# An attention kernel's PSUM banks and the order of work per position: three score banks, one bank for turned maxima and mix

### Which function is being tuned?

```python
# per core: x is (512, 128)
def _L0_ffn_ref(inputs, ew, act_w, We, be, Wq, Wk, Wv, Wo, ln_g, ln_b):   # 6 cells, 8 heads of 16
    nodes = {-1: inputs}; lind = 0
    for c in range(6):
        nsrc = min(c + 1, 5); snode = c - nsrc
        eq, ek, ev = (lind + nsrc - 1, lind, lind + nsrc // 2)
        in_q, in_k, in_v = (c - 1, snode, snode + nsrc // 2)
        q = ew[c, 0] * (nodes[in_q] @ We[eq] + be[eq])
        k = ew[c, 1] * (nodes[in_k] @ We[ek] + be[ek])
        v = ew[c, 2] * (nodes[in_v] @ We[ev] + be[ev])
        o = _mha(q, k, v, Wq[c], Wk[c], Wv[c], Wo[c])    # softmax over all 512 keys
        nodes[c] = act_w[c] * o + q
        lind += nsrc
    return _layernorm(nodes[5], ln_g, ln_b)
x = x + 0.5 * ffn(_layernorm(x))
x = x + attention(_layernorm(x))          # causal, 16 heads of 64, rotary
x = x + 0.5 * ffn(_layernorm(x))
```

### What was edited?

The scores get a third bank, and the turned maxima move into the mix's bank, in other columns. Turning now waits until the last mix has been read, and a mix until the last turned maxima have been placed. The copy of the maxima takes the 4 rows in use, not 32. In even positions the turn comes after both scores, and a mix, where there is one, before the second shifted score; in odd positions the turn comes ahead of the first shifted score and the jobs of the first place move behind the first score. ScalarE, VectorE and GpSimd orders follow, and some jobs move by a place. The diff, cut at "...":

```diff
 Q_AT = 12
 
 K_AT = 6
-V_AT = 2
+V_AT = 3
 
 OUT_AT = 2
 SUM_AT = 10
 
-FOLD_AT = 1
+FOLD_AT = 0
 Q1_AT = 0
-Q1_STEP = 4
+Q1_STEP = 6
...
         for c in range(1, CELLS):
             fold_at = FOLD_AT + 3 * (SLOTS * (c - 1) + EXP_LAG) if c > 1 else 1
             at(fold_at, "fold", c)
-            at(fold_at + 2, "fold_node", c)
+            at(fold_at + 3, "fold_node", c)
...
-        SCORE_BANKS = 2
-        score_bank, shifted_bank, mix_bank, neg_bank, project_bank, work_bank = (
-            bank("score", SCORE_BANKS), bank("shifted", 2), bank("mix"), bank("neg"), bank("project"), bank("work"))
+        SCORE_BANKS = 3
+        score_bank, shifted_bank, mix_bank, project_bank, work_bank = (
+            bank("score", SCORE_BANKS), bank("shifted", 2), bank("mix"), bank("project"), bank("work"))
+        neg_bank = mix_bank
 
         neg_turn = neg_bank[:, 0, 0:RB]
-        neg_rows = neg_bank[SHIFT_AT:ROWS, 0, 0:RB]
-        mix_out = mix_bank[:, 0, 0:RB]
+        neg_rows = neg_bank[SHIFT_AT:SHIFT_AT + SHIFT_ROWS, 0, 0:RB]
+        mix_out = mix_bank[:, 0, 2 * RB:3 * RB]
         work = work_bank[:, 0, 0:RB]
         project = project_bank[:, 0, :]
-        out_banks = [score_bank[:, 0, :], score_bank[:, 1, :], project_bank[:, 0, :], neg_bank[:, 0, :]]
+        out_banks = [score_bank[:, 0, :], score_bank[:, 1, :], project_bank[:, 0, :], score_bank[:, 2, :]]
...
         @block.tensor
         def _(pe):
             read = {}
+            turned_slots = [0]
...
                 pe.wait_ge(neg_split, n + 1)
                 wait(pe, neg_placed, n)
+                if "mix" in read:
+                    pe.wait_ge(*read["mix"])
+                turned_slots[0] = n + 1
                 pe.matmul(neg_turn, neg_parts[n % 4], sh.ident_h[:, :], start=True, stop=True).then_inc(neg_turned, 1)
...
                 c = g // GROUPS // R
                 pe.wait_ge(exp_done, 2 * GROUP_SLOTS * (g + 1))
                 pe.wait_ge(v_ready, c + 1)
-                wait(pe, mixed_ready, g)
+                claim("mix", mixed_ready, g + 1)
+                wait(pe, neg_placed, turned_slots[0])
...
-            spare = mix_bank[:, 0, :]
+            spare = shifted_bank[:, 1, :]
...
             for p in range(POSITIONS):
-                for j in jobs[p][0]:
-                    job(*j)
                 if p % 2 == 0:
+                    for j in jobs[p][0]:
+                        job(*j)
                     if 0 <= p - EXP_LAG < N:
                         shifted(p - EXP_LAG, 0)
                     if p < N:
                         scores(p, 0)
                     if p < EXP_LAG:
                         fill(pe, sh, spare, FILL_SCORE)
-                    if 0 <= p - TURN_LAG < N:
-                        turn(p - TURN_LAG)
                     if p < N:
                         scores(p, 1)
                     if p < EXP_LAG:
                         fill(pe, sh, spare, FILL_SCORE)
+                    if 0 <= p - TURN_LAG < N:
+                        turn(p - TURN_LAG)
                     for j in jobs[p][1]:
                         job(*j)
+                    for g in mixes[p]:
+                        mix(g)
                     if 0 <= p - EXP_LAG < N:
                         shifted(p - EXP_LAG, 1)
-                    for g in mixes[p]:
-                        mix(g)
                     for j in jobs[p][2]:
                         job(*j)
                 else:
                         scores(p, 0)
                     if p < EXP_LAG:
                         fill(pe, sh, spare, FILL_SCORE)
+                    for j in jobs[p][0]:
+                        job(*j)
+                    if 0 <= p - TURN_LAG < N:
+                        turn(p - TURN_LAG)
                     if 0 <= p - EXP_LAG < N:
                         shifted(p - EXP_LAG, 0)
-                    if 0 <= p - TURN_LAG < N:
-                        turn(p - TURN_LAG)
                     if p < N:
...
-                act.activation(queries[t % R][SHIFT_AT:ROWS, s * HU:(s + 1) * HU, :],
-                               neg_rows.unsqueeze(1).broadcast_to([ROWS - SHIFT_AT, HU, RB]), ACT.Copy)\
+                act.activation(queries[t % R][SHIFT_AT:SHIFT_AT + SHIFT_ROWS, s * HU:(s + 1) * HU, :],
+                               neg_rows.unsqueeze(1).broadcast_to([SHIFT_ROWS, HU, RB]), ACT.Copy)\
                     .then_inc(neg_placed, 1)
...
         @block.scalar
...
             for p in range(POSITIONS):
-                for j in jobs[p][0]:
-                    job(*j)
-                if 0 <= p - EXP_LAG < N:
-                    exp(p - EXP_LAG, 0)
                 if p % 2 == 0:
+                    for j in jobs[p][0]:
+                        job(*j)
+                    if 0 <= p - EXP_LAG < N:
+                        exp(p - EXP_LAG, 0)
                     if 0 <= p - TURN_LAG < N:
                         place_neg(p - TURN_LAG)
                     for j in jobs[p][1]:
                         job(*j)
+                    for j in jobs[p][2]:
+                        job(*j)
+                    for g in mixes[p]:
+                        mixed_out(g)
+                    if 0 <= p - EXP_LAG < N:
+                        exp(p - EXP_LAG, 1)
                 else:
-                    for j in jobs[p][1]:
-                        job(*j)
                     if 0 <= p - TURN_LAG < N:
                         place_neg(p - TURN_LAG)
-                if 0 <= p - EXP_LAG < N:
-                    exp(p - EXP_LAG, 1)
-                for g in mixes[p]:
-                    mixed_out(g)
-                for j in jobs[p][2]:
-                    job(*j)
+                    for j in jobs[p][0]:
+                        job(*j)
+                    for j in jobs[p][1]:
+                        job(*j)
+                    if 0 <= p - EXP_LAG < N:
+                        exp(p - EXP_LAG, 0)
+                    if 0 <= p - EXP_LAG < N:
+                        exp(p - EXP_LAG, 1)
+                    for g in mixes[p]:
+                        mixed_out(g)
+                    for j in jobs[p][2]:
+                        job(*j)
...
         @block.vector
...
                         job(*j)
                     if p < N:
                         maxima(p, 0)
+                    for j in jobs[p][1]:
+                        job(*j)
+                    for j in jobs[p][2]:
+                        job(*j)
                     if p < N:
                         maxima(p, 1)
                 else:
                     if p < N:
                         maxima(p, 0)
+                    for j in jobs[p][0]:
+                        job(*j)
+                    for j in jobs[p][1]:
+                        job(*j)
                     if p < N:
                         maxima(p, 1)
-                    for j in jobs[p][0]:
-                        job(*j)
-                for j in jobs[p][1]:
-                    job(*j)
-                for j in jobs[p][2]:
-                    job(*j)
+                    for j in jobs[p][2]:
+                        job(*j)
 
         @block.gpsimd
         def _(pool):
             offset_x()
             for p in range(POSITIONS):
                 if p % 2 == 0:
+                    for j in jobs[p][1]:
+                        job(*j)
+                    for j in jobs[p][2]:
+                        job(*j)
                     for j in jobs[p][0]:
                         job(*j)
+                    if p < N:
+                        split(p)
+                else:
                     if p < N:
                         split(p)
                     for j in jobs[p][2]:
                         job(*j)
                     for j in jobs[p][1]:
                         job(*j)
-                else:
-                    if p < N:
-                        split(p)
                     for j in jobs[p][0]:
-                        job(*j)
-                    for j in jobs[p][1]:
-                        job(*j)
-                    for j in jobs[p][2]:
                         job(*j)
```

More of the change, by code:

```diff
@@ L667, in _ @@
                         job(*j)
-                else:
+                    for j in jobs[p][2]:
[4 more added lines that the diff above has]
+                        exp(p - EXP_LAG, 1)
+                else:
+                    if 0 <= p - TURN_LAG < N:
+                        place_neg(p - TURN_LAG)
+                    for j in jobs[p][0]:
+                        job(*j)
                     for j in jobs[p][1]:
                         job(*j)
-                    if 0 <= p - TURN_LAG < N:
-                        place_neg(p - TURN_LAG)
-                if 0 <= p - EXP_LAG < N:
-                    exp(p - EXP_LAG, 1)
-                for g in mixes[p]:
-                    mixed_out(g)
-                for j in jobs[p][2]:
-                    job(*j)
+                    if 0 <= p - EXP_LAG < N:
[6 more added lines that the diff above has]
+                        job(*j)
```

### Where does the old version spend its time?

One profiled execution on the slowest core, in us unless ns is written; L12 is line 12 of the kernel. 1 busy time (PEld: TensorE's weight loads), 2 busy tenths in 40 slices (PEclk: granted clock), 3 DMA queues, 4 the chain that ended last, 5 costly groups with the idle time before them and its releaser, 6 DMA issues. The chain is left out here.

```text
span 621.9 us, 22344 instructions; the slowest of 8 cores (612.3 to 621.9 us)
## 1 busy us (share of the span) xinstructions
PE 557.7 (90%) x6626; PEld 387.4 (62%) x6626; DVE 412.2 (66%) x898; ACT 454.4 (73%) x1052; POOL 192.3 (31%) x554
## 2 busy tenths in 40 slices
PE   5799979999999998796999888899889999999994
PEld 3467757777777766334555654466667677767663
DVE  4377756777767764648887852377657767677763
ACT  2267668989899988364557654188879999899884
POOL 6242232423324221055344200242422424243210
PEclk9789998999999999998999999899999999999997
DMA  4635450221514110011111000541411503141100
GB/s 94 83 82 107 160 137 18 51 54 28 77 25 76 23 29 2 2 51 44 45 35 48 21 2 1 76 79 26 72 24 26 77 21 78 29 79 29 24 6 19
DMA packets 57041, 30.44 MB, mean 49 GB/s; under 512 B 43744, under 2 KB 54112, under 8 KB 56800
## 3 DMA queue, kind: packets, MB, share of 16 engines
q1 hardware_dynamic: 55200, 28.62, 22.9%
q10 hardware_dynamic: 1728, 0.39, 0.7%
HBM read 6.18 MB, written 0.26 MB: 10 GB/s over the span
## 5 line engine op out<-in xcount | busy, mean ns | idle before, releaser
L688 DVE TENSOR_REDUCE ffn_neg_max<-ffn_score 128x1 f32<-128x512 f32 x384 | 247.8, 686 | 104.7 <-PE ffn_score L424 103.6
L595 ACT ACTIVATE ffn_probs<-ffn_shifted 128x512 f32<-128x512 f32 x384 | 228.9, 596 | 16.8 <-PE ffn_shifted L440 11.4
L440 PE MATMUL ffn_shifted<-queries,keys 128*128 128x128 bf16 x1536 | 148.7, 219 | 2.8 <-ACT queries L603 2.5
L424 PE MATMUL ffn_score<-keys,queries 96*128 96x512 bf16 x384 | 138.8, 384 | 13.6 <-DVE ffn_neg_max L688 8.7
L440 PEld LDWEIGHTS ffn_shifted<-queries,keys 128*128 128x128 bf16 x1536 | 106.5, 97 | 41.5 <-issue 18.4
L830 POOL TENSOR_TENSOR neg_parts<-ffn_neg_max,zero 128x2 bf16<-128x2 f32 x192 | 37.4, 195 | 253.4 <-DVE ffn_neg_max L688 250.6
L453 PE MATMUL ffn_mix<-ffn_probs,values 128*32 128x128 f32 x3072 | 104.6, 277 | 2.9 <-ACT ffn_mixed L610 1.2
L453 PEld LDWEIGHTS ffn_mix<-ffn_probs,values 128*32 128x32 f32 x3072 | 80.0, 110 | 15.1 <-issue 9.0
L603 ACT ACTIVATE queries<-ffn_neg 32x256 bf16<-32x256 f32 x192 | 72.4, 377 | 5.7 <-PE ffn_neg L431 0.8
L424 PEld LDWEIGHTS ffn_score<-keys,queries 96*128 96x128 bf16 x384 | 37.8, 98 | 35.3 <-issue 22.9
L833 POOL TENSOR_TENSOR neg_parts<-ffn_neg_max,neg_parts 128x2 bf16<-128x2 f32 x192 | 37.4, 195 | 27.6 <-POOL neg_parts L830 0.4
(11 more groups left out here) (152 smaller groups left out, 745.3 us busy)
## 6 DMA issues: line engine op xcount, KB each, us to landing
keys<-ffn_k_parts SPq DMA_DIRECT2D x72, 128.0 KB, 4.1
queries<-ffn_q_parts SPq DMA_DIRECT2D x276, 32.0 KB, 2.0
fold_given<-in_cells SPq DMA_DIRECT2D x6, 513.5 KB, 5.4
aw_weights<-in_attention_weights SPq DMA_DIRECT2D x1, 2048.0 KB, 10.7
a_q_swap<-a_q_raw SPq DMA_DIRECT2D x28, 64.0 KB, 2.0
a_k_swap<-a_k_raw SPq DMA_DIRECT2D x28, 64.0 KB, 2.0
aw_tables<-in_rope SPq DMA_DIRECT2D x1, 512.0 KB, 11.6
queries<-ffn_q_parts ACTq DMA_DIRECT2D x12, 32.0 KB, 5.2
```

The source lines that it names most:

```text
L424: pe.matmul(score_bank[:, item % SCORE_BANKS, :], queries[t % R][0:TERM_ROWS, h, q * P:(q + 1) * P], keys[c % 2][0:TERM_ROWS, h, :], start ...
L440: mm = pe.matmul(shifted_bank[:, k, at * RB:(at + 1) * RB], keys[t // R % 2][:, h, j * P:(j + 1) * P], queries[t % R][:, h, :], start=True ...
L595: act.activation(probs[g % CHAIN][:, h, j:j + count, :].rearrange("p j q -> p (j q)"), shifted_bank[:, k, :], ACT.Exp).then_inc(exp_done, 1)
L688: dve.tensor_reduce(neg_max[n % 4][:, k:k + 1], score_bank[:, item % SCORE_BANKS, :], AX.X, ALU.max, negate=True).then_inc(max_done, 1)
```

### How fast was the old version?

| | |
|---|---|
| time, median of 3 | 625.28 us |
| the profiled execution | 623.46 us |
| its span, slowest core (cores 612.3 to 621.9) | 621.9 us |
| TensorE matmul busy | 557.7 us (90%) |
| ScalarE busy | 454.4 us (73%) |
| VectorE busy | 412.2 us (66%) |
| GpSimd busy | 192.3 us (31%) |

### What was expected?

TensorE and ScalarE share the limit, ScalarE taken as the tighter. Sum: 625.3 - 4 (scores) - 4 (value copy) + 10.5 (heads) = about 628 us; predicted 627 us, range 611 to 641.

### Faster or slower?

The edit hardly moved the run time (+0.49%).

The changed kernel takes 627.12 us, median of ten runs, against 624.88 us for ten of the kernel before; the ratio is 1.0049 (95% interval 1.0028 to 1.0071). That is half a per cent slower, 3 us. The profiled execution took 626.03 us with a span of 624.5 us; its cores lie between 620.5 and 624.5 us. The slowest core sets the time; the mean of the eight spans rose more, from 616.9 to 622.7 us in the two profiled executions.

What follows compares the result with a forecast made beforehand.

Steps and rivals of the forecast that it cites:

- the mix's wait for a copy costs nothing to 3 us: Bank shared by mix and maxima: mix waits for a copy ScalarE does first in the position, put at nothing to 3 us.
- of TensorE's 13.6 us ahead of scores I count 4 us: Scores wait for the maximum three items back, not two; about 4 us gained, since ScalarE is usually behind anyway.
- 219 ns less cover for the heads in 48 stages, 10.5 us: ScalarE's odd positions: copy of maxima, not an exponential, covers the wait for turned heads; 219 ns less each, 10.5 us added.
- ScalarE is the tighter one: Both feed-forward halves: ScalarE, busy 36.6 of 40 us almost back to back, limits more tightly than TensorE.
- the value copy gains 4 us: Value copy moves to an odd position behind the copy of maxima; 4 us gained for both halves.
- the copy of the maxima keeps its length on 4 partitions instead of 32: ScalarE's copy of maxima drops from 32 to 4 partitions but keeps 256 elements, so it gets no shorter.
- The reading that mixes all fall on odd positions: All mixes fall on odd positions, so the new place between the two shifted scores, only in even positions, stays empty.
- The forecast's other side: TensorE's hidden score-bank waits cause ScalarE's 3.4 us idle in 40; half gone, about 17 us faster; over 2% faster: 0.17.
- TensorE's 39.3 busy us of 40: TensorE's busy time in steady feed-forward stretches, which the prediction took as partly pipeline tails.

### Why the time came out as forecast, and the reasons did not

The change made the kernel half a per cent slower: 627.12 us against 624.88, ratio 1.0049 (1.0028 to 1.0071). The forecast was 627 us and no change that matters. The number and the direction hold, but by luck. The forecast took 4 us off for a third score bank, 4 off for a better place of the value copy, and added 10.5 for a longer wait of ScalarE for the turned heads. None of the three was right as a price. The forecast had no term for the wait ahead of turning the maxima, which makes up for most of what the scores gained, and it did not see that either half of the change alone costs 44 us or more.

**Where the time went.** TensorE's idle time ahead of scores fell from 13.6 to 3.8 us. Ahead of turning the maxima it rose from 0.0 to 7.8 us, of which 4.8 end with ScalarE's copy of the previous ones and 0.5 with its copy of the last mix. Ahead of mixes it rose from 2.9 to 4.4. As a whole it stayed: 64.2 us before and 64.0 after on the slowest core. The slowest core's 2.6 us more of span stand in TensorE's busy time (557.7 to 560.5 us).

**The main cause.** The third score bank removes waits for maxima, and the new place of turning, late in even positions and early in odd ones, brings about as much waiting for the copy between two turnings. The new orders are what keeps the shared bank's own wait small, and they need the third bank. With only the banks changed (a third for scores, mix and turned maxima in one) and every order kept, the kernel took 705.8 us, 13.0% more than before. With only the orders changed, it took 7.1% more, about 669 us. Together: 0.5% more. Two mechanisms tie them:

- Sharing a bank makes the mix wait until ScalarE has copied the turned maxima. In the old order that copy came late in the position, behind an exponential and the heads; TensorE idled 75.7 us ahead of its mixes (2.9 us before). Moving that one copy to the head of ScalarE's odd positions, and nothing else, cut the idle time to 17.7 us and the kernel from 705.8 to 650.1 us. The rest of the new orders brings it to 627, which no run takes apart fully; the order on TensorE counts there, for with the turning put ahead of the query, key and value products again the changed kernel took 642.9 us, 2.9% over the kernel before.
- The new orders need more slack between a score and its maximum, and the third bank gives it. With three banks allocated but each score made to wait as if there were two, the changed kernel stood at a ratio of 1.1005 (1.0866 to 1.1143) to the kernel before. The ratio rests on two executions, 682.0 and 691.9 us; four cores compared with the same four of the changed kernel took 54 us longer (677.3 us in the mean against 622.9). TensorE idled 33.6 us ahead of scores instead of 3.8. Part of this is VectorE's order, which puts a wait for a turned mix between the two maxima: on two score banks, with both maxima taken first, the new orders cost 4.8% instead of 7.1%.

**The step "the mix's wait for a copy costs nothing to 3 us".** For the mix's own wait in the changed kernel this holds: TensorE's idle time ahead of mixes rose by 1.5 us. But the forecast had no term for the turning itself. It waits for the copy before it, as it did in the kernel before, but now two turnings follow each other more closely: between 110 and 130 us the closest starts were 1.6 us apart before and 1.1 us after. The 7.8 us of idle time fit this. With the turning moved still earlier in odd positions, ahead of the products, these 7.8 us became 16.5. This is the term that was missing. Nor is the small price a property of the shared bank. With each score waiting as if for two banks, the shared bank cost 14 us in the new orders (677.3 us with it, 663.3 without, mean of the same four cores), and in the old orders the two bank changes together cost 81 us. What sharing costs beside three working score banks no run here shows, as a bank more would be needed than the eight that the kernel has.

**The step "of TensorE's 13.6 us ahead of scores I count 4 us".** The idle time did fall, to 3.8 us. But the third bank's worth is not what the kernel before waits for: it is what the changed one would wait for without it, 54 us where each score waited as if for two banks (51 to 68 us by the interval of the ratio). The 4 us priced a slack in an order that was being replaced. Idle time also understates such a wait: in that run TensorE's idle time on core 5 was 25 us above the changed kernel's and its busy time 28 us, for the same matmuls at the same granted clock (0.988).

**The step "219 ns less cover for the heads in 48 stages, 10.5 us".** The wait came almost as computed: ScalarE's idle time ahead of the heads' copy rose from 8.1 to 16.9 us. The price did not. With the heads' copy put back between the exponentials that idle time fell to 0.2 us, and the kernel took 632.1 us, ratio 1.0104 (1.0017 to 1.0190), no faster. The 16.7 us reappeared as 17.0 us ahead of the copies of mixes and nodes, which TensorE releases, and TensorE waited 6.5 us instead of 2.7 for the later copy of the heads. So the step failed at "ScalarE is the tighter one": the two engines wait for each other in turn. ScalarE's busy time was even 11.2 us less after the change (443.2 against 454.4) with no gain in time.

**The step "the value copy gains 4 us".** Between 400 and 600 us its wait fell from 7.0 to 6.1 us, most of it still one wait of over 5 us, and waits of 1.1 us in all between 100 and 240 us went away. Over the whole execution ScalarE's idle time ahead of this copy fell from 15.6 to 14.4 us: one or two us, not four. That the copy of the maxima keeps its length on 4 partitions instead of 32 was right: 376 ns against 377.

**The reading that mixes all fall on odd positions** holds: after the change too the timeline has each mix behind the second shifted score of its position, so the place that the change gives it in even positions is not used.

**The forecast's other side**, 608 us with half of ScalarE's idle time gone, did not come. ScalarE's idle time moved from exponentials (16.8 to 4.4 us) to the copy of turned maxima (5.7 to 28.3 us). That the waits gained and lost come out so nearly equal is a coincidence as far as the runs show, and with it the hit of the forecast; no run derives one from the other.

On the reading itself: TensorE's 39.3 busy us of 40 were the warning that was set aside. The Trainium skill, in "Perfetto Trace Analysis", section "Identifying the Most-Contended Engine", says that matmul busy time is a poor measure of how near the limit TensorE is, as matmuls are pipelined. This trace agrees, as in the changed kernel's timeline one score takes 0.38 us and two together take 0.60; but it does not follow that another engine is the limit. With the turning put ahead of the products, ScalarE waited 19 us less for the turned maxima, and the kernel was 2.4 points slower than the changed one. TensorE's idle time ahead of turning rose from 7.8 to 16.5 us, and ScalarE's ahead of the copies of mix, query product and key product rose by 8.6, 6.8 and 6.8 us. So the order in which TensorE serves ScalarE counts, and no run here makes either engine alone the limit.

### What carries over to other kernels?

Where two buffers are merged to free a third, price the merger in the old order and the new order separately: the new wait's cost is set by how late its releaser stands in its engine's program, and one small copy moved forward may be worth more than the buffer (here 56 us for a copy of 377 ns). A wait that grows, or one that vanishes, on an engine next to the limit is not a term of the sum until a run shows that it does not just move to the next instruction. And a slack that looks worth 4 us in the old order may be what the new order stands on. Where a sum hits the time, compare its terms with the waits all the same: here the sum was right to 1 us and left out a wait of 7.8.

### What did the hardware show that was not expected?

Two exponentials that ScalarE runs one directly behind the other take 1.08 us together, though each record is 596 ns long. From the changed kernel's timeline:

```profile
154.06 1.08 ACT L603 ACTIVATE ffn_probs<-ffn_shifted 128x512 f32<-128x512 f32 x2
```

The records overlap by 0.11 us; over 96 odd positions that is about 10.6 us, which accounts for ScalarE's busy time in exponentials falling from 228.9 to 218.0 us at an unchanged mean. The Trainium skill, "ScalarE: Activation LUTs", section "What ACT_TABLE_LOAD costs", puts the overlap of back-to-back activations at about 93 ns; this trace has a little more.

The shared bank's two waits cannot simply be left out, although mix and turned maxima use different columns. The Trainium skill, "PSUM — Partial Sum Buffer", section "PSUM bank collisions raise a hardware error", says that two engines must not touch one bank in the same group of 32 partitions at the same time, at whatever address. No run here shows a collision; what the runs show is what keeping clear of it costs: 14 us in the new orders with scores two deep, and 81 us in the old orders, together with the third score bank.
